# A two-stage image kernel: another order of the work inside one tile's period of the second stage

**Profiler page.** The page is one execution under the profiler, slowest core; times in us unless marked ns, Lnnn a source line. Parts: engine busy times, 40 slices in busy tenths (PEclk is TensorE's granted clock), DMA queues, the critical chain, the costliest instruction groups (busy, mean ns, idle before and its releaser), DMA issues.

```text
span 6917.4 us, 141133 instructions
## 1 busy us (share of the span) xinstructions
PE 6153.7 (89%) x46582; PEld 4951.3 (72%) x46582; DVE 5361.0 (78%) x10321; ACT 5144.1 (74%) x7335; POOL 1087.0 (16%) x554
## 2 busy tenths in 40 slices
PE   1888886599999999999999999999999999999998
PEld 1666662377777777777777777777777777777776
DVE  3777755588888888888888888888888888888887
ACT  5888851277777777777777777777777777777776
POOL 7999941200000000000000000000000000000000
PEclk8888888899999999999999999999999999999998
DMA  7888832333333333333333333333333333333332
GB/s 287 299 301 299 298 122 97 138 103 114 114 114 114 114 114 114 114 114 114 114 114 114 114 114 114 114 114 114 114 114 114 114 114 114 114 114 114 114 114 95
DMA packets 529058, 945.37 MB, mean 137 GB/s; under 512 B 380944, under 2 KB 414832, under 8 KB 496240
## 3 DMA queue, kind: packets, MB, share of 16 engines
q1 hardware_dynamic: 495616, 936.28, 38.5%
q10 hardware_dynamic: 33280, 8.39, 0.5%
q0 software_dynamic: 112, 0.05, 0.0%
HBM read 622.70 MB, written 321.91 MB: 137 GB/s over the span
## 4 chain that ended last, share of the span: by engine, by line
issue 56%; PE 17%; DVE 11%; POOL 11%; ACT 4%; DMA 1%; DVEq 0%; POOLq 0%; SPq 0%; ACTq 0%
POOL arena L516 8%; PE pair L1728 5%; DVE arena L1191 3%; PE pair L1769 2%; PE pair L1805 2%; DVE arena L1289 2%; PE pair L1795 2%; DVE arena L1225 1%; PE pair L1841 1%; DVE arena L1372 1%; PE pair L1827 1%; DVE arena L1346 1%; ACT arena L792 1%; POOL arena L520 1%; ACT arena L769 1%
## 5 line engine op out<-in xcount | busy, mean ns | idle before, releaser
L1728 PE MATMUL pair<-turn,arena 128*128 128x164 f32 x8192 | 1262.0, 307 | 4.9 <-DVE arena L1225 3.5
L1728 PEld LDWEIGHTS pair<-turn,arena 128*128 128x128 f32 x8192 | 1153.5, 190 | 123.2 <-issue 109.3
L1795 PEld LDWEIGHTS pair<-arena,dft_col 64*128 64x128 f32 x8192 | 932.0, 227 | 337.6 <-issue 183.0
L1795 PE MATMUL pair<-arena,dft_col 64*128 64x256 f32 (+1 forms) x8192 | 1132.5, 441 | 3.6 <-ACT arena L792 2.6
L1769 PE MATMUL pair<-dft_row,arena 128*128 128x128 f32 x8192 | 1031.2, 279 | 114.9 <-ACT arena L764 114.9
L1769 PEld LDWEIGHTS pair<-dft_row,arena 128*128 128x128 f32 x8192 | 954.3, 192 | 133.3 <-ACT arena L764 125.8
L1191 DVE SCALAR_TENSOR_TENSOR arena<-arena,pair 128x1024 f32<-128x1024 f32 x512 | 624.5, 1220 | 421.3 <-PE pair L1701 410.2
L552 POOL TENSOR_TENSOR arena<-arena 128x1 f32<-128x1 f32 x128 | 70.4, 550 | 4329.7 <-DVE arena L1208 4329.7
L769 ACT ACTIVATE arena<-pair 128x1024 f32<-128x1024 f32 x512 | 517.0, 1010 | 276.1 <-PE pair L1769 276.1
L714 ACT ACTIVATE arena<-arena 128x1024 bf16<-128x1024 f32 x512 | 583.2, 1139 | 178.8 <-DVE arena L1191 178.8
L1289 DVE TENSOR_TENSOR arena<-arena 128x1024 f32<-128x1024 f32 x512 | 677.3, 1323 | 17.0 <-DVE arena L1283 0.2
(11 more groups left out here) (233 smaller groups left out, 9946.2 us busy)
## 6 DMA issues: line engine op xcount, KB each, us to landing
arena<-in_x SPq DMA_DIRECT2D x256, 2048.0 KB, 7.7
out<-arena SPq DMA_DIRECT2D x512, 512.0 KB, 4.1
arena<-low SPq DMA_DIRECT2D x768, 68.0 KB, 2.5
low<-arena SPq DMA_DIRECT2D x96, 256.0 KB, 2.0
map_turn<-arena SPq DMA_DIRECT2D x256, 64.0 KB, 1.5
arena<-map_turn SPq DMA_DIRECT2D x1024, 16.0 KB
col_sums<-arena ACTq DMA_DIRECT2D x32, 256.0 KB, 3.9
arena<-col_sums SPq DMA_DIRECT2D x128, 64.0 KB, 3.8
```

The source lines that it names most:

```text
L1728: ins = mm(at_, X[u][:, (c0 + c) * P:(c0 + c + 1) * P], turn[:, :], start=True, stop=True)
L1795: ins = mm(dst[:, :, low_:32], dft_col[s, w], AH[s, 8 * k:8 * k + 8, t, 0:32 - low_], start=(low_ == 0), stop=(low_ == 1))
```

**Starting point.**

| quantity | value |
|---|---|
| time, median of 3 runs | 6924.72 us (6923.56 to 6925.41) |
| the profiled execution's own time | 6919.25 us |
| its span in the trace | 6917.4 us |
| TensorE busy | 6153.7 us, 89% |
| VectorE busy | 5361.0 us, 78% |
| ScalarE busy | 5144.1 us, 74% |
| GpSimd busy | 1087.0 us, 16% |
| bytes moved by DMA | 945.37 MB, mean 137 GB/s |

**Reference program.**

```python
x = x + _L0_conv_ref(_gn(x), ...)
x = x + _L1_conv_ref(_gn(x), ...)

def _L1_conv_ref(x, w1, b1, gn_gamma, gn_beta, w_dw, b_dw, w_pw, b_pw, w_fp, b_fp):
    gx = x.reshape(bg, cg, h, w)
    x_h, x_w = gx.mean(axis=3, keepdims=True), gx.mean(axis=2, keepdims=True)
    ...
    gated = gx * sigmoid(xh_g) * sigmoid(transpose(xw_g))
    mu, var = gated.mean(...), gated.var(...)
    x1 = (gated - mu) / sqrt(var + EPS) * gn_gamma + gn_beta
    dw = conv_general_dilated(gx, w_dw, (1, 1), ((1, 1), (1, 1)), feature_group_count=cg) + b_dw
    x2 = einsum('oc,bchw->bohw', w_pw, dw) + b_pw
    freq_mag = abs(fft.rfft2(gx, norm='ortho'))
    fmap = _bilinear_resize(freq_mag.mean(axis=-1), h, w)
    freq_feat = fmap * w_fp.sum(axis=1) + b_fp
    s1, s2 = softmax(x1.mean(axis=(-2, -1))), softmax(x2.mean(axis=(-2, -1)))
    wts = einsum('bc,bchw->bhw', s1, x2) + einsum('bc,bchw->bhw', s2, x1)
    return gx * sigmoid(wts[:, None] + freq_feat)
```

**Change tried.** On TensorE, the first step of the column transform moves in front of the statistics matmul and of arguments 2 and 3, and the Nyquist column behind them; the sum's turn moves behind fill 4 and the map of frequencies behind fill 5; the first step of the row transform no longer waits for the two pads. On ScalarE, the squares of column steps 0 and 1 come before the square over the gated tile, and both roots and the turned sums come inside the fills of the next tile, behind the group sums. On VectorE, the normalisation is cut in two halves (quarters 0 and 3, then 1 and 2), and the weights stand between the multiplications 2 and 3. The semaphores follow, and VectorE copies two parameters of a tile into MEAN where it copied one.

```diff
-ARG_ROWS = [0, 1, 3, 2]
+ARG_ROWS = [0, 3, 1, 2]
...
-        tensor_spectrum = steps("tensor_spectrum", [f"b{k}" for k in range(4)] + ["nyq"]
-                                + [f"d{k}" for k in range(4)] + ["t"])
-        scalar_spectrum = steps("scalar_spectrum", [f"b{k}" for k in range(4)] + ["nyq"]
-                                + [f"d{k}" for k in range(4)] + ["gsum", "fm", "fmap"])
+        tensor_spectrum = steps("tensor_spectrum", [f"b{k}" for k in range(4)]
+                                + ["d0", "nyq", "d1", "d2", "d3"] + ["t"])
+        scalar_spectrum = steps("scalar_spectrum", [f"b{k}" for k in range(4)]
+                                + ["d0", "nyq", "d1", "d2", "d3"] + ["gsum", "fm", "fmap"])
         scalar_root = steps("scalar_root", ["root0", "root1"])
...
-        vector_back = steps("vector_back", ["wmap", "mean"] + [f"mul{q}" for q in range(4)])
+        vector_map = steps("vector_map", ["wmap"])
+        vector_back = steps("vector_back", ["mean"] + [f"mul{q}" for q in range(4)])
...
-                    if k == 3 and before is not None:
-                        frequencies(before)
                     if k == 1:
                         gate_columns(i, u)
                         if before is not None:
                             group_sums(before)
+                            root(before, 0)
+                            root(before, 1)
                     if k == 4 and before is not None:
-                        frequency_map(before)
+                        frequencies(before)
                 edge = bank[2 * FILL_PAIRS[5]][:, TURN + P:2 * TURN].rearrange("p (t g) -> p t g", g=NG)
                 act.activation(TP[0:64, :, 33, :], edge[64:128, :], ACT.Copy).then_inc(scalar_turn.done("pad0"), 1)
                 act.activation(TP[64:128, :, 33, :], edge[0:64, :], ACT.Copy).then_inc(scalar_turn.done("pad1"), 1)
+                if before is not None:
+                    frequency_map(before)
 
             def rows_done(i, k):
 
...
-                act.wait_ge(vector_spectrum.sem, vector_spectrum.at(i, f"d{2 * s + 1}"))
+                act.wait_ge(vector_spectrum.sem, vector_spectrum.at(i, "d3" if s else "nyq"))
...
                     sigmoid(i - 1, 0)
                     sigmoid(i - 1, 1)
-                nyquist(i)
+                squares(i, 0)
                 if back:
                     sigmoid(i - 1, 2)
                     sigmoid(i - 1, 3)
+                nyquist(i)
+                squares(i, 1)
                 gate_stats(i, new)
-                for k in range(3):
+                for k in range(2, 4):
                     squares(i, k)
-                root(i, 0)
-                squares(i, 3)
-                root(i, 1)
                 if new:
                     turned(i + 1, 1 - u, i)
                 else:
+                    root(i, 0)
+                    root(i, 1)
                     group_sums(i)
...
-                for q in (0, 3, 1, 2):
+
+            def normalise_quarters(i, u, quarters):
+                par = PAR[u]
+                dve.wait_ge(vector_front.sem, vector_front.at(i, "shift"))
+                for q in quarters:
+                    if begun(i - 2):
+                        dve.wait_ge(vector_back.sem, vector_back.at(i - 2, f"mul{ARG_ROWS.index(q)}"))
                     dve.tensor_scalar(natural_rows(X[u], q), XS[:, q * 1024:q * 1024 + 1024].rearrange("p (h w) -> p h w", w=64),
                                       par[:, 6:7], par[:, 7:8], ALU.mult, ALU.add).then_inc(vector_front.done(f"gx{q}"), 1)
 
...
-            def weights(i):
+            def gate_variance(i):
                 dve.wait_ge(vector_gate.sem, vector_gate.at(i, "gmsq"))
                 dve.wait_ge(scalar_gate.sem, scalar_gate.at(i, "sq"))
                 dve.scalar_tensor_tensor(SM[:, 4:5], SM[:, 1:2], 1.0 / PIX, SM[:, 3:4], op0=ALU.mult,
                                          op1=ALU.subtract).then_inc(vector_gate.done("gvar"), 1)
+
+            def weights(i):
                 dve.wait_ge(scalar_gate.sem, scalar_gate.at(i, "expcol"))
                 dve.reciprocal(SM[:, 13:14], SM[:, 11:12]).then_inc(vector_gate.done("rsum"), 1)
                 dve.wait_ge(vector_gate.sem, vector_gate.at(i, "rsum"))
...
                 if new:
                     variance(i + 1, 1 - u)
+                squares(i, 0)
+                if new:
+                    normalise(i + 1, 1 - u)
+                    normalise_quarters(i + 1, 1 - u, (0, 3))
+                squares(i, 1)
                 gate_small(i)
+                gate_variance(i)
                 if back:
                     multiply(i - 1, 1 - u, 2)
-                    multiply(i - 1, 1 - u, 3)
-                nyquist(i)
-                squares(i, 0)
-                squares(i, 1)
-                if new:
-                    normalise(i + 1, 1 - u)
-                squares(i, 2)
-                squares(i, 3)
                 weights(i)
                 weight_map(i)
                 if new:
                     column_sums(i + 1, 1 - u)
+                if back:
+                    multiply(i - 1, 1 - u, 3)
                 constant(i)
+                if new:
+                    normalise_quarters(i + 1, 1 - u, (1, 2))
+                nyquist(i)
+                squares(i, 2)
+                squares(i, 3)
+                if new:
+                    filter_mean(i + 1, 1 - u)
                 frequency_sum(i, 0)
                 frequency_sum(i, 1)
-                if new:
-                    filter_mean(i + 1, 1 - u)
                 if back:
...
-                if k == 0:
-                    pe.wait_ge(scalar_turn.sem, scalar_turn.at(i, "pad1"))
-                elif k >= 2:
+                if k < 2:
+                    pe.wait_ge(scalar_turn.sem, scalar_turn.at(i, "pad1" if k else "a5"))
+                else:
...
-                pe.wait_ge(scalar_spectrum.sem, scalar_spectrum.at(i, "b3"))
+                pe.wait_ge(scalar_spectrum.sem, scalar_spectrum.at(i, "d0"))
...
-            def column_transform(i, k):
-                if k in (1, 2):
+            def column_transform(i, k, new=True):
+                if k == 0:
+                    pe.wait_ge(scalar_spectrum.sem, scalar_spectrum.at(i, "b3"))
+                    if new:
+                        pe.wait_ge(vector_front.sem, vector_front.at(i + 1, "add3"))
+                elif k < 3:
                     if begun(i - 1):
                         pe.wait_ge(scalar_back.sem, scalar_back.at(i - 1, f"sig{k + 1}"))
                 else:
-                    pe.wait_ge(scalar_spectrum.sem, scalar_spectrum.at(i, "nyq" if k == 0 else "d0"))
+                    pe.wait_ge(scalar_spectrum.sem, scalar_spectrum.at(i, "nyq"))
...
                 row_gate(i)
+                column_transform(i, 0, new)
                 if new:
                     stats(i + 1, 1 - u)
-                nyquist(i)
                 if back:
                     arguments(i - 1, 2)
                     arguments(i - 1, 3)
-                for k in range(4):
+                nyquist(i)
+                for k in range(1, 4):
                     column_transform(i, k)
                 weight_map(i)
                 if new:
@@ -1874,14 +1899,14 @@
                 group_sum(i)
                 if new:
                     turn_fill(i + 1, 1 - u, 2)
-                frequency_turn(i)
-                if new:
                     turn_fill(i + 1, 1 - u, 3)
                     turn_fill(i + 1, 1 - u, 4)
                     pointwise(i + 1)
+                frequency_turn(i)
+                if new:
+                    turn_fill(i + 1, 1 - u, 5)
                 frequency_map(i)
                 if new:
-                    turn_fill(i + 1, 1 - u, 5)
                     logits(i + 1)
```

More of the change, by code:

```diff
@@ L264, in build @@
         CS = carve(64)
-        MEAN = carve(1)
+        MEAN = carve(2)
         FRL = carve(GC)
@@ L340, in build @@
         scalar_turn = steps("scalar_turn", [f"{n}{k}" for k in range(len(TURN_FILLS)) for n in "ta"] + ["pad0", "pad1"])
-        tensor_spectrum = steps("tensor_spectrum", [f"b{k}" for k in range(4)] + ["nyq"]
-                                + [f"d{k}" for k in range(4)] + ["t"])
-        scalar_spectrum = steps("scalar_spectrum", [f"b{k}" for k in range(4)] + ["nyq"]
-                                + [f"d{k}" for k in range(4)] + ["gsum", "fm", "fmap"])
+        tensor_spectrum = steps("tensor_spectrum", [f"b{k}" for k in range(4)]
+                                + ["d0", "nyq", "d1", "d2", "d3"] + ["t"])
+        scalar_spectrum = steps("scalar_spectrum", [f"b{k}" for k in range(4)]
+                                + ["d0", "nyq", "d1", "d2", "d3"] + ["gsum", "fm", "fmap"])
         scalar_root = steps("scalar_root", ["root0", "root1"])
-        vector_spectrum = steps("vector_spectrum", ["nyq"] + [f"d{k}" for k in range(4)] + ["sum0", "sum1"])
+        vector_spectrum = steps("vector_spectrum", ["d0", "d1", "nyq", "d2", "d3", "sum0", "sum1"])
```

(24 more changed lines are left out.)

**Outcome.** The edit saved 4.9% of the run time.

The kernel after takes 6582.68 us (median of 4 runs, 6580.83 to 6586.12) beside 6925.07 us for the kernel before in the same runs. The ratio is 0.9506, with a 95% interval of 0.9489 to 0.9522: 342.4 us less, or 2.7 us in each of 128 periods.

What follows compares the result with a forecast made beforehand. The prediction took a nearly full TensorE, its gaps and clock, to bound the 43.1 us period, run 128 times. 1.7 - 0.3 - 0.9 = 0.5 us a period, 64 us in all, plus a little for the clock: 6850 us, range 6760 to 6930.

Steps and rivals of the forecast that it cites:

- closed gaps: TensorE's waits before the statistics matmul and for VectorE's weights and column sums, claimed to close for 1.7 us a period.
- a table load: ScalarE's 1.28 us table switch back, now in the softmax, claimed mostly hidden by small gaps there, costing 0.3 us.
- the end of the period: Group sums to next row transform: 9.0 us estimated against 8.15 before, giving back 0.9 us despite the closed pad gap.
- a little: Unsized gain if denser work shortens TensorE's about 3.5 us at half clock in the column transform.
- The 0.5 us ahead of the statistics: TensorE's 0.5 us gap before the statistics matmul, claimed to be filled by the column step.
- the wait for the weights: TensorE's 0.6 us wait for VectorE's weights, claimed to close because they are ready some 2 us earlier.
- the 0.5 us for the column sums: TensorE's wait for VectorE's column sums, put at 0.6 us and claimed to close with the earlier weights.
- The strongest way to the other side: Load of x some 4 us later, map delayed: arguments or sigmoids waiting 1 us more gives about 6985 us; slower 0.14.

**Why the prediction was wrong in size and right in direction.**

The main cause of the measured outcome is TensorE's granted clock, together with an order on VectorE that lets it show. Before, TensorE ran 6.4 us of each period at half clock, 1.2 GHz (819 us in 127 periods); after, 0.2 us (27 us in all). Its busy time fell by 303 us where the span fell by 336 us, and its idle time only from 2.8 to 2.7 us a period. With the early column step alone put back, half clock returned (758 us) and the kernel took 6925.7 us, as before. With 2.0 us of unread matmuls per period in the place of the step, and nothing else changed, it took 6730.2 us. More work made it 195.5 us faster, with half clock down to 109 us: no closed wait explains that. And the clock was not enough by itself. The same dummy matmuls in the kernel before brought half clock down to 72 us and left the time at 6921.6 us, because VectorE's weights were ready 18.6 us after the row gate all the same, so that the old order takes 43.1 us at full clock too. In the kernel after they are ready at 15.5 us.

The forecast sum was 1.7 us for closed gaps, less 0.3 us for a table load, less 0.9 us for the end of the period: 0.5 us a period, 64 us in all. The measured sum is 3.27 us between the row gate (the small matmul behind the row transform) and the group sums (20.13 to 16.86 us), 0.02 us ahead of them, less 0.64 us at the end of the period: 2.65 us. Point by point:

- **The clock was named, but priced as "a little". This step failed.** From 6925 us, less 64 us, to the forecast 6850 us some 11 us are left for it, 0.1 us a period. The prediction had read about 3.5 us at half clock from one period (4000 to 4043 us, granted 0.96), which costs up to 1.7 us where TensorE is full. It was not the common period either: 113 of 127 had about 6.8 us, which costs up to 3.4 us. Of the 3.27 us gained between the row gate and the group sums, TensorE's idle time gives 0.3 us; the other 2.9 us are matmuls that take less time.
- **The gaps, counted as 1.7 us, gave 0.3 us there.** The 0.5 us ahead of the statistics closed, and so did the wait for the weights. But the 0.5 us for the column sums stayed, and new short waits came. The weights did come earlier, by 3.1 us where some 2 us were foreseen; that did not close gaps so much as make room for the shorter matmuls. In the kernel before TensorE waited for VectorE in exchange for the clock: in the period that the prediction read, the row gate to the end of the convolution's map took 14.15 us and the rest up to the group sums 5.79 us; in a period with twice the half clock these were 15.84 and 4.69 us. VectorE's chain and TensorE at half clock were two limits side by side, 43.1 us and 43.3 us, and neither was to be had alone.
- **The 0.3 us for the table load in the softmax did not show.** From the first row step to the end of the row gate the period took 13.11 us before and 13.09 us after, with the 1.28 us load now inside.
- **The end of the period was foreseen well.** From the end of the group sums to the next row step, 9.0 us were estimated against 8.15 us before; it took 8.77 us (4035.79 to 4044.56 us). Its weight was underrated: with only the map and the pads put back at the end of TensorE's period, the kernel took 6921.0 us. Of the 2.6 us a period that this costs, 1.6 us are the longer chain, and some 1.0 us came with the half clock (304 us) that followed the waits.
- **The strongest way to the other side, the late load of x and the map's transfers, did not come.** TensorE idled 9.5 us in all for the map's rows in the whole kernel after, 7.4 us before.
- That the change would be faster was right, but the gaps that carried the forecast gave almost nothing net, so the direction was partly luck. The range of 6760 to 6930 us did not hold 6582.7 us, because it was laid around a sum with some 11 us for the clock.

No part carries the gain alone. Put on the kernel before by itself, the column step took 6982.9 us. TensorE came earlier, waited 1.85 us for a normalised quarter in two periods of three, and in most of these the clock fell there: in one, 24 fills took 6.34 us, at full clock they take 3.60 us. With VectorE's order alone put back in the kernel after, it took 7054.0 us, mostly for the late weights: its periods without half clock took 44.01 us too.

On the levels the traces agree with the Trainium skill, "TensorE: Matmul & The Clock Gate", section "What's actually happening": it says that the clock gate knows a half and a full rate and sets it by how busy the engine has recently been. Every record of the second stages here is 0.50 or 1.00. One reading of the skill does not carry here: the section "HAM oscillation — how this bites in real kernels" tells of an engine that loses its clock because it idles for data. In the kernel before, TensorE was listed busy for 1.00 of each us from 4012 to 4018 us, and the clock fell to 0.50 in it, during arguments that contract over 32 of 128 rows. TensorE had been idle for 0.5 us just ahead, not for long. Whether the rows in use or the short gaps count is not told apart by these runs. Eight full matmuls of 128 rows, and likewise a column step of 64 rows at the same place, kept the clock up in the stretch behind them (granted 1.00 in both).

**What to carry to other kernels.**

Read the granted clock for many periods of a loop, in slices of a microsecond, before any gap is priced: a stretch at half clock makes the engine look busy, and cost up to half its length here (6.8 us of it made 15.84 us out of 12.3). Here one dense step moved between a wait and the thin matmuls behind it gave the clock back. Where the order can't be changed at once, a few unread matmuls in such a place tell in one run what the clock is worth. And test what the period is without the loss: if another engine's chain ends at the same time, as VectorE's did here at 43.1 us against 43.3 us, both have to go before either shows.

**What the runs showed of the hardware that was not expected.**

- Adding 2.0 us of TensorE work to each period made a kernel 195.5 us faster (6925.7 to 6730.2 us).
- Half clock followed short waits, when TensorE was full again: with the end of the period put back, a row step took 3.45 us in place of 2.05 us behind waits of 0.86 and 0.89 us. It didn't follow each time: in 41 of that kernel's 127 periods the row steps ran at full clock behind the same waits.
- GpSimd's two one-column operations (the power of -0.5 of the front's and of the gate's variance) took 0.55 us each before, and 0.97 us and 1.58 us after, with the same shapes. The traces show when. In 254 of the 255 cases after, a VectorE operation had begun some 0.1 us earlier and was still running, and GpSimd's ended 0.4 us after it; the one other case took 0.55 us. In the kernel before no such operation was still running 0.1 us behind their start, and all took 0.55 us. They lie on the way to the weights: in the periods read, VectorE waited 0.7 us for the gate's power before, and 0.4 us for each of the two after. What a gap on VectorE at that place would give was not run. The gate's power in a period of before, then of after, with the multiplication that had begun ahead of it and the wait behind it:

```profile
4028.17 0.55 POOL L556 TENSOR_TENSOR arena<-arena 128x1 f32<-128x1 f32 x1 [8.08 <-DVE arena L1320]
```

```profile
4029.72 1.28 DVE L1385 SCALAR_TENSOR_TENSOR arena<-arena 128x1024 f32<-128x1024 f32 x1
4029.82 1.58 POOL L557 TENSOR_TENSOR arena<-arena 128x1 f32<-128x1 f32 x1 [3.23 <-DVE arena L1327]
...
4031.51 0.16 DVE L1335 TENSOR_TENSOR arena<-arena 128x1 f32<-128x1 f32 x1 [0.43 <-POOL arena L557]
```
